# Order of work inside a turn, on four engines, and the numbers of the retention's PSUM ring

**Profiler page.** How to read it: one execution, slowest core, us unless ns; L and a number is a source line. 1 busy time by engine, 2 the same in 40 slices (tenths; PEclk the granted TensorE clock), 3 DMA queues, 4 the chain that set the end, 5 groups by cost and what they waited for, 6 DMA issues and landing times. The chain is left out here.

```text
span 1293.8 us, 28852 instructions
## 1 busy us (share of the span) xinstructions
PE 1123.1 (87%) x8704; PEld 934.9 (72%) x8705; DVE 743.4 (57%) x2100; ACT 533.9 (41%) x1368; POOL 393.7 (30%) x357
## 2 busy tenths in 40 slices
PE   4578898998989989899899898987279999999995
PEld 3467787787878778787788787875147777777774
DVE  6445766667666675676656766665834434434431
ACT  2224534435354353443544535435424444344442
POOL 1322243142331423324223243141113333333332
PEclk8689998998999999899899999997669999999998
DMA  4110101101011011010110101004423333333332
GB/s 160 58 29 2 38 26 45 36 16 36 31 39 36 25 37 45 16 36 25 45 36 16 36 25 45 29 18 156 179 51 58 61 58 60 59 57 57 61 59 28
DMA packets 46574, 62.46 MB, mean 48 GB/s; under 512 B 8624, under 2 KB 39104, under 8 KB 46416
## 3 DMA queue, kind: packets, MB, share of 16 engines
q1 hardware_dynamic: 31952, 44.05, 10.7%
q0 software_dynamic: 14592, 18.02, 8.4%
HBM read 38.52 MB, written 23.48 MB: 48 GB/s over the span
## 5 line engine op out<-in xcount | busy, mean ns | idle before, releaser
L1778 POOL DMA_INDIRECT out<-yo,yi x72 | 111.6, 1549 | 231.5 <-DMA out<-yo,yi 175.6
L1510 ACT ACTIVATE pr<-psum,nmx 128x256 f32<-128x256 f32 x256 | 118.9, 488 | 64.5 <-DVE nmx L1083 64.5
L535 PE MATMUL psum<-w,xT 128*128 x432 | 122.0, 419 | 0.8 <-DVE xT L1386 0.8
L1716 POOL TENSOR_TENSOR ctx_l<-ctx_raw,ctx_h 128x1024 fp32r<-128x1024 f32 x16 | 38.2, 2386 | 269.9 <-ACT ctx_h L1496 269.9
L535 PE MATMUL psum<-w,hT 128*128 x864 | 119.8, 288 | 0.0
L1391 DVE TENSOR_TENSOR hT<-psum,hT 128x512 fp32r<-128x512 f32 x72 | 49.8, 691 | 105.1 <-ACT hT L1651 105.1
L535 PEld LDWEIGHTS psum<-w,hT 128*128 128x128 f32 x864 | 106.9, 189 | 0.1
L1083 DVE TENSOR_REDUCE nmx<-psum 128x2 f32<-128x512 f32 x128 | 79.3, 682 | 46.7 <-PE psum L535 46.6
L1651 ACT ACTIVATE hT<-psum 128x512 fp32r<-128x512 f32 x72 | 43.2, 600 | 121.7 <-PE psum L900 121.7
L718 PE MATMUL psum<-ident,pr 128*128 128x128 f32 x512 | 86.9, 340 | 3.1 <-ACT pr L1510 3.1
L535 PEld LDWEIGHTS psum<-w,xT 128*128 128x128 f32 x432 | 78.2, 195 | 14.6 <-issue 1.2
(11 more groups left out here) (212 smaller groups left out, 2644.4 us busy)
## 6 DMA issues: line engine op xcount, KB each, us to landing
xt<-slot_in SPq DMA_DIRECT2D x72, 130.0 KB, 2.0
ctx_raw<-in_ctxT SPq DMA_DIRECT2D x16, 512.0 KB, 3.3
w<-in_ew SPq DMA_DIRECT2D x16, 512.0 KB, 6.8
xa<-in_x SPq DMA_DIRECT2D x16, 256.0 KB, 3.6
out<-xc SPq DMA_DIRECT2D x16, 256.0 KB, 2.2
mrow<-in_maskrow SPq DMA_DIRECT2D x16, 128.0 KB, 3.6
slot_in<-pad SPq DMA_DIRECT2D x9, 130.0 KB, 2.2
out<-yo,yi POOLq DMA_INDIRECT x72, 3.7
```

What stands on the lines that cost most here:

```text
L535: return nc.tensor.matmul(o, l, r, start=first, stop=last)
L1510: ins = A.activation(pr[:, h, :], xbank(n)[:, g * T:(g + 1) * T], ACT.Exp, bias=nmx[:, t, h:h + 1], accum_out=rsum[:, t, h:h + 1])
L1716: G.tensor_tensor(ctx_l[:].rearrange("p c s -> p (c s)"), ctx_raw[:].rearrange("p c s -> p (c s)"), ctx_h[:].rearrange("p c s -> p (c s)") ...
L1778: G.indirect_dma_start(out[:, :], bass.IndirectOffsetOnAxis(ap=yi[:, k:k + 1], axis=0), yo[:, k, :], None, compute_op=ALU.add).then_inc(ad ...
```

**Old kernel.**

- time, median of 3: 1295.84 us (1295.29 to 1297.23)
- the profiled execution's own time: 1295.61 us
- its span: 1293.8 us
- TensorE matmul busy: 1123.1 us (87%)
- VectorE busy: 743.4 us (57%)
- ScalarE busy: 533.9 us (41%)
- GpSimd busy: 393.7 us (30%)
- TensorE busy from 300 to 650 us: 317.69 us of 350, granted clock 0.95 of full

**Computes.**

```python
x = x + retention(layernorm(x))           # 8 heads, xpos rotation of q and k, decay mask, group norm, silu gate
x = x + cross_attention(ctx, layernorm(x), mask)   # 8 heads, softmax over 256 context rows, [tgt, update] @ W_out
x = x + moe(layernorm(x))

def retention(h):
    q, k, v = split(h @ w_qkv.T); q, k = xpos(q, k)
    out = ((q @ k.T) * scale * decay_mask) @ v            # per head
    return silu(h @ w_gated.T) * groupnorm(out) @ w_proj.T

def moe(t):                                               # t: 4096 rows
    logits = silu(t @ rw1 + rb1) @ rw2 + rb2
    w = softmax(top_2(logits))
    eo = silu(t @ ew1[e] + eb1[e]) @ ew2[e] + eb2[e]
    return t + sum_e w[e] * eo[e]                         # inside the layer's last addition
```

**Change tried.** The lists of the four engines are put in another order. On TensorE the first values (`r_v`) come before the transposes of q and k, the second gate (`r_g(i, 1)`) before the second values, the router's first matmul (`z_r1`) just ahead of the retention's scores, the attention's transposes between the groups of scores, the router's logits (`z_lg`) behind `r_out` and its ranks (`z_rank`) behind the second transposes. VectorE, ScalarE and GpSimd follow: on VectorE `x_max(j, 1)` comes behind all of `r_decay`, and `z_slots` behind the last `x_probs`; on ScalarE `high_context` comes behind `x_probs(j, 1, 2)`; on GpSimd `root(i + 1, 0)` comes ahead of `low_context`. In the retention's ring the first values and second gate take new numbers. The work itself is the same.

```diff
--- before.py
+++ after.py
@@ -22,10 +22,10 @@
 
 
 
-R_ITEMS = (["dve"] * 4 + ["dve"] * 2 + ["act"] * 2 + ["dve"] + ["dve"] * 8 + ["dve"] * 3 + ["act"]
+R_ITEMS = (["dve"] * 4 + ["act"] + ["dve"] * 3 + ["act"] + ["dve"] * 8 + ["dve"] * 3 + ["act"]
            + [None] + ["dve"] * 2)
-(R_XT, R_QK, R_G, R_QT, R_KT, R_V, R_S, R_O, R_VAR, R_GT, R_RB) = (
-    0, 1, (3, 8), 4, 5, (6, 7), (9, 10, 11, 12, 13, 14, 15, 16), 17, 19, 20, 22)
+(R_XT, R_QK, R_G, R_V, R_QT, R_KT, R_S, R_O, R_VAR, R_GT, R_RB) = (
+    0, 1, (3, 7), (4, 8), 5, 6, (9, 10, 11, 12, 13, 14, 15, 16), 17, 19, 20, 22)
 R_TRIOS = ((0, 1, 2), (3, 4, 5), (6, 7))
 X_ITEMS = (["dve"] * 3 + ["act"] * 5 + ["act", "dve"] * 2 + ["act"] * 4 + ["act", "dve"] * 2
            + ["act", "act", "dve", "dve", "dve", "act"])
@@ -798,32 +798,34 @@
                 if x: x_y(j)
                 if z: z_t3(k)
                 if r: r_qk(i)
-                if z: z_r1(k, 0)
-                if x: x_t2(j)
-                if z: z_r1(k, 1)
                 if r: r_g(i, 0, 0)
                 if r: r_g(i, 0, 1)
-                if x: x_q(j)
-                if r: r_qkt(i)
-                if x: x_v(j, 1)
+                if x: x_t2(j)
                 if r: r_v(i, 0, 0)
                 if r: r_v(i, 0, 1)
+                if x: x_q(j)
+                if x: x_v(j, 1)
+                if r: r_qkt(i)
                 if x: x_scores(j, 0)
+                if r: r_g(i, 1, 0)
+                if r: r_g(i, 1, 1)
                 if r: r_v(i, 1, 0)
                 if r: r_v(i, 1, 1)
-                if r: r_g(i, 1, 0)
-                if r: r_g(i, 1, 1)
+                if z: z_r1(k, 0)
+                if z: z_r1(k, 1)
+                if r: r_scores(i, R_TRIOS[0])
+                if x: x_probs(j, 0, 0)
+                if x: x_probs(j, 0, 1)
+                if r: r_scores(i, R_TRIOS[1])
+                if x: x_probs(j, 0, 2)
+                if x: x_probs(j, 0, 3)
+                if r: r_scores(i, R_TRIOS[2])
+                if x: x_scores(j, 1)
+                if r: r_out(i)
                 if z: z_lg(k)
-                if r: r_scores(i, R_TRIOS[0])
-                for h in range(4):
-                    if x: x_probs(j, 0, h)
-                if z: z_rank(k)
-                if r: r_scores(i, R_TRIOS[1])
-                if x: x_scores(j, 1)
-                if r: r_scores(i, R_TRIOS[2])
-                if r: r_out(i)
                 for h in range(4):
                     if x: x_probs(j, 1, h)
+                if z: z_rank(k)
                 if r: r_var(i)
                 if x: x_u(j)
                 if x: x_rb(j)
@@ -843,13 +845,14 @@
             pe.wait_ge(const_lo, C_G)
             r_g(0, 0, 0)
             r_g(0, 0, 1)
+            pe.wait_ge(const_lo, C_V)
+            r_v(0, 0, 0)
+            r_v(0, 0, 1)
             r_qkt(0)
-            pe.wait_ge(const_lo, C_V)
-            for t in range(TPB):
-                for half in range(KD):
-                    r_v(0, t, half)
             r_g(0, 1, 0)
             r_g(0, 1, 1)
+            r_v(0, 1, 0)
+            r_v(0, 1, 1)
             for trio in R_TRIOS:
                 r_scores(0, trio)
             r_out(0)
@@ -1198,30 +1201,29 @@
                 if x: x_x1(j)
                 if z: z_sum(k)
                 if x: x_norm2(j)
-                if r: r_rotate(i, (0,))
+                if r: r_rotate(i, (0, 1))
+                if r: r_gate(i, 0)
                 if x: low_t2(j)
-                if r: r_rotate(i, (1,))
-                if z: z_r1(k)
                 if x: x_q(j)
-                if r: r_gate(i, 0)
                 if x: low_q(j)
                 if r: r_low_qk(i)
                 if x: x_max(j, 0, range(4))
                 if r: r_gate(i, 1)
+                if r: r_decay(i, R_TRIOS[0])
+                if x: x_probs(j, 0, 1)
+                if r: r_decay(i, R_TRIOS[1])
+                if x: x_probs(j, 0, 3)
+                if r: r_decay(i, R_TRIOS[2])
+                if z: z_r1(k)
+                if x: x_max(j, 1, range(4))
                 if z: z_route(k)
-                if r: r_decay(i, R_TRIOS[0])
                 if z: z_pick(k)
-                if x: x_probs(j, 0, 1)
-                if x: x_probs(j, 0, 3)
-                if r: r_decay(i, R_TRIOS[1])
-                if x: x_max(j, 1, range(4))
-                if r: r_decay(i, R_TRIOS[2])
-                if z: z_slots(k)
                 if more: r_norm1a(i + 1)
-                if more: r_norm1b(i + 1)
                 if x: x_rinv(j)
                 if x: x_probs(j, 1, 1)
                 if x: x_probs(j, 1, 3)
+                if z: z_slots(k)
+                if more: r_norm1b(i + 1)
                 if r: r_z(i)
                 if r: r_var(i)
                 if x: x_u(j)
@@ -1550,29 +1552,29 @@
                 if r: r_xt(i)
                 if x: x_v(j, 0)
                 if z: z_t3(k)
-                if x: x_t2(j)
-                if z: z_r1(k)
                 if r: keep_x(i)
                 if r: r_g(i, 0)
+                if x: x_t2(j)
+                if r: r_v(i, 0)
                 if x: high_q(j)
+                if x: x_v(j, 1)
                 if r: r_qkt(i)
-                if x: x_v(j, 1)
-                if r: r_v(i, 0)
                 if x: x_exp(j, 0, 0)
                 if x: x_exp(j, 0, 1)
+                if r: r_g(i, 1)
+                if x: x_exp(j, 0, 2)
                 if r: r_v(i, 1)
-                if x: x_exp(j, 0, 2)
-                if r: r_g(i, 1)
                 if x: x_exp(j, 0, 3)
-                if z: z_route(k)
+                if z: z_r1(k)
                 if x: x_probs(j, 0, 0)
                 if x: x_probs(j, 0, 2)
-                if r: high_context(i)
                 for h in range(4):
                     if x: x_exp(j, 1, h)
+                if z: z_route(k)
                 if r: r_sq(i)
                 if x: x_probs(j, 1, 0)
                 if x: x_probs(j, 1, 2)
+                if r: high_context(i)
                 if x: x_u(j)
                 if r: high_k(i)
                 if r: r_gt(i)
@@ -1598,11 +1600,11 @@
             high_const(w_g[:], g_raw, ld["wg"], 16)
             high_const(w_vc[:], vc_raw, wvc_done, KD)
             r_g(0, 0)
+            r_v(0, 0)
             r_qkt(0)
-            r_v(0, 0)
-            r_v(0, 1)
             keep_x(0)
             r_g(0, 1)
+            r_v(0, 1)
             high_const(w_s[:], s_raw, ld["ws"], 16)
             high_const(w_t[:], t_raw, ld["wt"], 16)
             high_const(w_o[:], o_raw, ld["wo"], 16)
@@ -1737,8 +1739,8 @@
                 if isinstance(i, int) and i == 0: root(0, 0)
                 if x: root(i - 1, 1)
                 if r: rotate(i)
+                if not isinstance(i, int) or i < B - 1: root(i + 1, 0)
                 if r: low_context(i)
-                if not isinstance(i, int) or i < B - 1: root(i + 1, 0)
                 if z: scatter(i - 2)
                 if r: groups(i)
                 if r: low_keys(i)
```

**Effect.** Change in run time: +4.6%.

The changed kernel takes 1354.87 us (median of 4, 1351.05 to 1360.89) against 1295.57 us for the kernel before beside it: a ratio of 1.0465, with a 95% interval from 1.0438 to 1.0491. It is 59.3 us slower, more than the forecast of 1318 us and just outside its range. The profiled execution took 1351.05 us, its span is 1349.3 us.

What follows compares the result with a forecast made beforehand. The prediction took TensorE to bound the turns; longer waits behind the late scatter, less earlier copies and the filled rotation wait, summed to +1.5 us a turn, about 22 us, giving 1318 us, 8 times in 10 between 1276 and 1350 us.

Steps and rivals of the forecast that it cites:

- late scatter in front of the power: GpSimd: slots, context subtraction, scatter and power follow the last copies in line; TensorE waits some 3 us more a turn.
- copies that end earlier: VectorE: last copies of the attention's probabilities end only about 1 us earlier, since more work shares one line.
- 10.3: Behind the last copies: slots and delayed context subtraction 1.7, scatter 5.0, power with parts 3.6 us, together 10.3 us.
- net of +1.5 us a turn: Sum per turn: +3.2 - 1 - 0.9 + 0.2 us, in 14 or 15 turns about 22 us.
- second gate's wait: TensorE: expected to turn into a similar wait for the second values, which ScalarE copies between exponentials.
- the rotation alone: TensorE: the rotation's wait, about 0.9 us a turn, is filled with values and attention work.
- half-clock stretch of the kernel before: TensorE behind the gate's wait: clock at half, so 3.4 us of transposes are worth 1.7 us.
- favourable case: Filled waits keep TensorE's clock at full, giving 1280 us; faster by over 0.2% had a chance of 0.30.
- forecast's other side: Clock full, copies 4 us earlier, late scatter takes back 3.2 us: 1280 us; faster by over 0.2% had chance 0.30.

**Why the prediction had the direction right and the size wrong.**

**The main cause.** The change makes the router's scatter late, and in GpSimd's list the scatter stands ahead of the power for the group norm, whose result TensorE must transpose before it can go on. The four issues of the scatter and the power with its parts take 5.3 and 3.6 us in a row, and TensorE waits 33.0 us for them in 14 turns. Swapping the two calls in the changed kernel takes it from 1354.87 to 1317.09 us, 37.8 of the 59.3 us lost. The other 21 us are TensorE's clock and not its waits: with the swap TensorE idles 48.3 us between 170 and 855 us, against 61.4 in the kernel before, but at a granted clock of 0.91 against 0.95 it gets through 5,327 matmuls in place of 5,524. With 13 matmuls a turn that compute nothing used on top of the swap, the clock in that stretch rose to 0.99 and the time fell to 1291.66 us, a little under the kernel before.

**Right: the late scatter in front of the power.** The forecast said that scatter and power would follow the last copies of the attention's probabilities, and that TensorE would wait some 3 us more for the scales in each turn, less 1 us for copies that end earlier; it waited 2.4 us (33.0 / 14). The power and its parts ended 12.1 us behind the copies (453.50 against 441.41), not 10.3: the slots took 1.4 us longer than expected, as told below. The forecast named the slots and the context subtraction as both standing ahead of the scatter; either alone is enough. Moving only the slots in the kernel before cost 53.2 us, moving only the context 72.1 us, and putting the router's stream back in the changed kernel, slots included, with the context left late, cost another 32.5 us.

**Right in sum, by luck: the waits.** The forecast's net of +1.5 us a turn was a sum of waits, and TensorE's idle time did grow by 1.5 us a turn (81.4 against 61.4 us in 13 turns). The terms behind it came out otherwise. The forecast let the second gate's wait turn into a similar one for the second values, and the copies come 1 us earlier. The wait for the gate, up to 1.7 us a turn, went, that for the second values hardly came up (0.3 us, once in all turns), and in the turn read the copies came 2.9 us earlier. But short waits behind VectorE came up elsewhere: for the attention's normed rows (12.1 us in 14), the last copies (11.8 in 26), the rotation's bank (7.4 in 14), the reciprocals (6.9 in 13) and the router's picks (6.5 in 14). Without the wait for the scales, TensorE's listed waits fell only from 66.6 to 53.6 us in these turns, 0.9 us a turn, close to what the forecast had for the rotation alone.

**The step that failed: the sum had no term for the clock in the new order.** The forecast priced the half-clock stretch of the kernel before at 1.7 us in the transposes alone, and let the clock change in the favourable case only. What it lacks is longer busy time: in 13 turns TensorE was busy for 655.0 us against 625.0, with nearly the same matmuls (5,572 and 5,540 in the records), at a mean clock of 0.93 against 0.95. That is 2.3 us a turn, which with the 1.5 us of waits makes the 3.85 measured. It stands where the half clock moved to: over these turns the attention's output product took 42.8 us in place of 25.2 and the products of the context keys 87.1 in place of 68.4, while the transposes of the probabilities, half of which ran at half clock before, fell from 69.0 to 53.7. The forecast did not ask where TensorE would be thin in the new order. The change puts the logits, the second transposes, the ranks and the variance in a row, so that matmuls of 8 columns stand together with three waits on VectorE of 0.46 to 0.84 us; behind them the clock falls to 0.50, and in the turn read the output product takes 3.11 us, where the kernel with swap and fillers needs 1.97. Long waits for the scales can bring a second fall: behind the wait of 3.64 us that ends at 509.58 the clock is 0.66 from 510 to 520 us, and that turn took 58.4 us against the 55.9 of its neighbours. With 1.5 us a turn forecast and 3.85 measured, the time missed the upper end of the range, 1350 us, by 4.9 us.

**The forecast's other side did not come about.** It let the filled waits keep the clock at full, with copies 4 us earlier, and the late scatter take only part of that back, for 1280 us. The copies came 2.9 us earlier, but the clock fell. Even with the scatter out of the way and the clock held up by matmuls that nobody reads, the kernel took 1291.66 us.

**Where the moves' gain went.** With the router's stream put back in the changed kernel and the power ahead of the scatter, little but the moves of the retention and the attention is left: 1296.61 us against 1296.57. Between 170 and 855 us TensorE idled 32 us less, but at a clock of 0.89 against 0.95 it was busy for 32 us longer with as many matmuls. The waits were filled, and the clock took the gain back.

**What to carry to other kernels.**

When a step is moved later, follow it through every in-order list that it passes: what stands behind it there, on an engine that is a third busy, may be what the bound engine needs next, and two independent moves can make it late, so that undoing one proves nothing. Put the work that the critical engine waits for ahead of work that only has to be done some time in the turn; in the changed kernel that is one swap of two lines, worth 37.8 us. And be wary of gathering TensorE's thin work (matmuls of a few columns) next to its waits, though no run here parts the one from the other: look at the granted clock of each stretch, not only at busy and idle time, since waits saved can come back as matmuls at half speed.

**What the runs showed of the hardware.**

**A VectorE operation of 0.18 us took 1.62 us while GpSimd subtracted.** The product of the one-hot picks and the ranks has both its inputs in SBUF. Its shortest, median and longest time in ns over 16 turns, in the kernel before and after:

```profile
L1185 DVE TENSOR_TENSOR pm<-oh,row x16: 180/181/183, 160.9 to 929.5; 128x32 f32<-128x32 f32 x16
```

```profile
L1188 DVE TENSOR_TENSOR pm<-oh,row x16: 181/1616/2015, 160.2 to 984.1; 128x32 f32<-128x32 f32 x16
```

In the turn read, it starts at 441.60 and ends at 443.22; GpSimd's context subtraction runs from 440.82 to 443.17. The copies from PSUM and the two additions with a PSUM input just before it kept their durations beside the same subtraction. In the last two turns, without a subtraction, it is back at 181 ns, and in the four kernels of the experiments in which the slots or the context stood elsewhere it never took more than 183 ns. This put 1.4 us more ahead of the scatter. It also went the other way: in the changed kernel one issue of the scatter took 1.36 to 1.37 us in the 7 turns in which it began some 0.15 us behind the start of VectorE's product `uT`, which has two inputs in SBUF, and 0.96 to 0.97 us in those in which it began first or at the same time. The Trainium skill, "SBUF — State Buffer", section "Who interferes with whom", says that a VectorE instruction with two SBUF inputs contends with a GpSimd instruction that reads SBUF, over a shared pair of ports that is locked by one of them at a time. This trace agrees, with 1.62 us against 0.18: the product began behind the subtraction and ended 0.05 us behind its end.

**The clock fell behind matmuls of 8 columns and short waits, and useless matmuls paid.** TensorE was busy for 3.31 of 4.00 us from 436 to 440 us in the changed kernel, with mostly such matmuls, and the granted clock fell to 0.72 and 0.50 in the next two stretches. With the power ahead of the scatter it fell to 0.56 and 0.50 behind the same work; with 13 matmuls of 256 columns added between, it stayed at 1.00 there, and the kernel was 25.4 us faster for 2.3 us a turn of work that nobody reads. The fillers stood in for waits and for thin work at once, so which of the two let the clock fall stays open. The Trainium skill, "TensorE: Matmul & The Clock Gate", section "The HAM clock gate", describes two levels, of which the lower is the default and activity brings the higher. The rows here show the same two levels, 0.50 and 1.00, with values between them where a stretch holds both. Busy time alone did not tell which was granted: the kernel before was busy for only 3.05 of 4.50 us from 422.8 to 427.3 us, and its clock was 1.00 there and in the stretch behind.
